# Row taps of pack 1 in turned rows, four products at a time, and other owners for two units' gating

**Profile.** How to read it: one execution, slowest core, us unless ns; L and a number is a source line. 1 busy time by engine, 2 the same in 40 slices (tenths; PEclk the granted TensorE clock), 3 DMA queues, 4 the chain that set the end, 5 groups by cost and what they waited for, 6 DMA issues and landing times.

```text
span 49.3 us, 1744 instructions
## 1 busy us (share of the span) xinstructions
PE 42.2 (86%) x686; PEld 33.3 (68%) x686; DVE 34.8 (71%) x119; ACT 17.1 (35%) x48; POOL 20.4 (41%) x47
## 2 busy tenths in 40 slices
PE   0799999598599999999995999999999679999600
PEld 0776589496368895839953866867878357999400
DVE  0203788979489899950649999779999486989600
ACT  4601754075330031305538043669365350100000
POOL 3790000000599980000000000896999879990000
PEclk9999999999999999999999999999999999999999
DMA  0397302323000000000000000000000000001551
GB/s 0 119 206 160 53 7 87 46 62 96 6 0 13 0 0 0 13 0 0 0 0 0 13 7 0 0 0 0 13 0 0 0 0 7 0 0 53 160 178 35
DMA packets 3541, 1.65 MB, mean 33 GB/s; under 512 B 2158, under 2 KB 3534, under 8 KB 3534
## 3 DMA queue, kind: packets, MB, share of 16 engines
q1 hardware_dynamic: 3486, 1.51, 12.2%
q10 hardware_dynamic: 48, 0.03, 0.2%
HBM read 1.02 MB, written 0.52 MB: 31 GB/s over the span
## 4 chain that ended last, share of the span: by engine, by line
PE 73%; DVE 10%; ACT 7%; issue 3%; POOL 1%; POOLq 0%; DVEq 0%; ACTq 0%
PE bank L979 13%; PE bank L896 12%; PE bank L998 11%; PE bank L846 11%; PE bank L921 5%; PE bank L957 4%; PE bank L829 4%; PE bank L876 3%; PE bank L1006 3%; PE bank L907 3%; PE bank L862 2%; DVE xn_tok L551 1%; DVE z_tok L594 1%; ACT p_copy L477 1%; DVE m_t L564 1%
## 5 line engine op out<-in xcount | busy, mean ns | idle before, releaser
L373 POOL TENSOR_TENSOR gated<-p_copy,gater 128x512 f32<-128x512 f32 x9 | 9.2, 1047 | 1.1 <-ACT p_copy L477 0.9
L979 PE MATMUL bank<-we,t 32*128 32x256 f32 x64 | 7.7, 399 | 0.8 <-ACT p_copy L477 0.8
L979 PEld LDWEIGHTS bank<-we,t 32*128 32x128 f32 x64 | 5.0, 184 | 2.6 <-issue 2.1
L346 POOL TENSOR_TENSOR q_sb<-xn,p_sb 128x240 f32<-128x240 f32 x4 | 2.8, 702 | 9.3 <-DVE z_tok L594 9.2
L896 PE MATMUL bank<-xn,m_t 32*32 32x240 f32 (+3 forms) x224 | 6.1, 353 | 0.6 <-DVE m_t L564 0.6
L477 ACT ACTIVATE p_copy<-bank 128x512 f32<-128x512 f32 x9 | 5.0, 593 | 3.6 <-PE bank L979 3.5
L846 PE MATMUL bank<-z_tok,xn_tok 32*32 32x224 f32 (+3 forms) x256 | 5.6, 311 | 0.6 <-DVE z_tok L594 0.6
L379 POOL TENSOR_TENSOR gate<-mix,w1st 128x128 f32<-128x128 f32 x2 | 0.8, 408 | 12.5 <-DVE mix L731 12.5
L998 PE MATMUL bank<-ident,gated 128*128 128x128 f32 x48 | 6.0, 275 | 0.0
L998 PEld LDWEIGHTS bank<-ident,gated 128*128 128x128 f32 x48 | 5.3, 141 | 0.7 <-POOL gated L373 0.3
L743 DVE TENSOR_TENSOR gated<-bank,gater 128x512 f32<-128x512 f32 x7 | 4.5, 685 | 1.6 <-PE bank L979 1.6
(11 more groups left out here) (106 smaller groups left out, 62.4 us busy)
## 6 DMA issues: line engine op xcount, KB each, us to landing
x_sb<-in_x_dram SPq DMA_DIRECT2D x2, 128.0 KB, 2.1
x_sb<-in_x_dram SPq DMA_DIRECT2D x1, 256.0 KB, 3.0
out_dram<-out_sb SPq DMA_DIRECT2D x2, 128.0 KB, 1.7
out_dram<-out_sb SPq DMA_DIRECT2D x2, 96.0 KB, 1.8
wr_sb<-in_L_ffn_expert_w_dram SPq DMA_DIRECT2D x4, 32.0 KB
p_sb<-in_L_conv_p_dram SPq DMA_DIRECT2D x1, 128.0 KB
w_sb<-in_L_conv_w_dram SPq DMA_DIRECT2D x1, 112.0 KB
w_sb<-in_L_conv_w_dram SPq DMA_DIRECT2D x1, 84.0 KB
```

The costliest lines, as they stand in the source:

```text
L373: pool.tensor_tensor(unit_slot(unit), p_copy[:, k, :, :, :], unit_gates(unit), ALU.mult).then_inc(s_srp, 1)
L979: ins = pe.matmul(product_bank(unit)[:, half * EC:(half + 1) * EC], t1[rows, p, half * TOK:(half + 1) * TOK], we[rows, :], start=True, sto ...
```

**Starting point.**

- median of 3 runs: 51.05 us (50.89 to 51.52)
- profiled execution: 51.09 us, span 49.3 us
- TensorE matmul busy: 42.2 us (86%)
- VectorE / GpSimd / ScalarE busy: 34.8 (71%) / 20.4 (41%) / 17.1 us (35%)
- chain that ended last: TensorE 73%, VectorE 10%, ScalarE 7%
- granted TensorE clock: full in all 40 slices
- gate product of one unit: GpSimd 1.05 us, VectorE 0.69 us

**Reference program.**

```
n  = layernorm over channels of x
t3 = p3 * (p2 * seven row shifts of n)             # (n, 224, 256)
t7 = conv of n with w7, 7 taps along a row         # (n, 224, 256)
t8 = n @ t3^T / 16;   t9 = t8 @ t7 / sqrt(224)     # attention without softmax
t6 = 3 depthwise taps, 3 rows apart, of roll(p4 * n, 1 column)
x  = x + t9 - t6
t  = x as 4096 tokens of 32
probs = softmax(layernorm(t) @ router_w + router_b);  top 2 of 8 experts, renormalised
out = t + sum over the 2 chosen of p * (t @ expert_w[e] + expert_b[e])
```

**Modification.** Pack 1's row taps come in turned rows. A second copy of x (`x_res`) and of the normalised pack 1 (`xn_res`) is made by DMA with partitions turned by 32, the second one issued by ScalarE. GpSimd and VectorE then make pack 1's taps where the column taps land, VectorE adds them, and pack 1's product with the identity goes; pack 3 keeps it. Pack 0's four units use banks 2 and 3 only, and units 2 and 3 are made between two parts of half 1's column taps. Packs 1 and 3 get their four products without a break. GpSimd gates unit 2 in place of unit 4; VectorE gates unit 4, and all its units after half 1's gates. ScalarE empties the combined weights after half 0's correlations, not before, and half 1's mixing product is split in two. In `expert_products`, which is unchanged, a unit waits for the unit that was last in its bank.

```
@@ -36,7 +36,7 @@
     QE = QUADS * E
 
 
-    POOL_UNITS = [0, 1, 3, 4, 5, 6, 7, 8, 9]
+    POOL_UNITS = [0, 1, 2, 3, 5, 6, 7, 8, 9]
     VECTOR_UNITS = [v for v in range(N) if v not in POOL_UNITS]
     SUM_ORDER = [0, 1, 2, 3, 4, 5, 6, 7]
     PAIRED = {2 * SH: "gpsimd", 2 * SH + 1: "gpsimd", 3 * SH: "vector", 3 * SH + 1: "vector"}
...
@@ -152,7 +155,7 @@
         ps_route = bank[6]
         ps_squares = [bank[2], bank[3]]
 
-        ps_p = [[bank[2 + n] for n in range(QUADS)] for _ in range(PACKS)]
+        ps_p = [[bank[2 + (n if p else n % 2)] for n in range(QUADS)] for p in range(PACKS)]
         ps_w = bank[7]
 
         def turn(p):
...
@@ -271,7 +276,10 @@
             return gated[:, p * SH:(p + 1) * SH, :, n, :]
 
         def wait_t1(engine, p):
-            engine.wait_ge(s_t1[p % PH], p // PH + 1)
+            if p < PACKS - 1:
+                engine.wait_ge(s_t1, p + 1)
+            else:
+                engine.wait_ge(s_t1a, 1)
 
         def group_of(p):
             return [g for g, (q, n) in enumerate(GROUPS) if q <= p < q + n][0]
...
@@ -342,10 +353,13 @@
                 pool.memset(rev[:, :, e:e + 1], float(E - e)).then_inc(s_rev, 1)
 
             def rolled(p):
-
-                pool.tensor_tensor(q_sb[:, p, :, 1:W], xn[:, p, :, 0:W - 1], p4_sb[:, :, 0:W - 1],
+                rows = xn[:, p, :, :]
+                if p == 1:
+                    pool.wait_ge(d_xn, 32)
+                    rows = xn_res[:, :, :]
+                pool.tensor_tensor(q_sb[:, p, :, 1:W], rows[:, :, 0:W - 1], p4_sb[:, :, 0:W - 1],
                                    ALU.mult).then_inc(s_q, 1)
-                pool.tensor_tensor(q_sb[:, p, :, 0:1], xn[:, p, :, W - 1:W], p4_sb[:, :, W - 1:W],
+                pool.tensor_tensor(q_sb[:, p, :, 0:1], rows[:, :, W - 1:W], p4_sb[:, :, W - 1:W],
                                    ALU.mult).then_inc(s_q, 1)
 
             def bias_weights():
...
@@ -381,10 +395,10 @@
                                    ALU.mult).then_inc(s_gate, 1)
 
             gates(0)
-            for unit in POOL_UNITS[:7]:
+            for unit in POOL_UNITS[:6]:
                 gate_products(unit)
             gates(1)
-            for unit in POOL_UNITS[7:]:
+            for unit in POOL_UNITS[6:]:
                 gate_products(unit)
             for t in range(SH):
                 paired_sum(pool, "gpsimd", 2 * SH + t)
...
@@ -420,6 +434,9 @@
             rstd_start1(0)
             squares(2)
             rstd_start1(1)
+            act.wait_ge(s_xn, 1)
+            act.dma_start(xn_res[C:128, :, :], xn[0:128 - C, 1, :, :]).then_inc(d_xn, 16)
+            act.dma_start(xn_res[0:C, :, :], xn[128 - C:128, 1, :, :]).then_inc(d_xn, 16)
 
             def weights_out():
 
...
@@ -443,16 +460,16 @@
                                ps_gt[1][0:KC[1], 0:PH * 128],
                                ACT.Copy, scale=p3_sb[0:KC[1], 1:2]).then_inc(s_gts, 1)
 
-            def second_pack(h):
-                p = h * PH + 1
+            def last_pack():
+                p = PACKS - 1
                 act.wait_ge(s_conv, p + 1)
-                act.activation(t1[:, p, :], ps_conv[p][:, 0:S], ACT.Copy).then_inc(s_t1[1], 1)
+                act.activation(t1[:, p, :], ps_conv[p][:, 0:S], ACT.Copy).then_inc(s_t1a, 1)
 
             def square2(p):
                 h, b = p // PH, p % PH
                 if h == 1:
 
-                    act.wait_ge(s_pcopy, b + 1)
+                    act.wait_ge(s_pcopy, b + 3)
                 act.wait_ge(s_small, SMALL_BANKS * h + b + 1)
                 act.activation(squared(h, b).rearrange("p (t n) c -> p t (n c)", n=QUADS),
                                small_centred(h, b), ACT.Square, scale=float(C) ** -0.5).then_inc(s_sq2, 1)
...
@@ -482,24 +499,25 @@
                 act.wait_ge(s_gtg, h + 1)
                 act.activation(gt_tok[:, h, :], ps_gate[h][:, 0:TOK], ACT.Copy).then_inc(s_gtok, 1)
 
-            weights_out()
             g_out(0)
             gt_out(0)
+            weights_out()
             g_out(1)
             gt_out(1)
-            second_pack(0)
             square2(0)
             square2(1)
             rstd_start2(0)
             for unit in POOL_UNITS[:2]:
                 product_copy(unit)
             second_weight(0)
-            second_pack(1)
+            for unit in POOL_UNITS[2:4]:
+                product_copy(unit)
+            last_pack()
             square2(2)
             square2(3)
             gates_out(0)
             rstd_start2(1)
-            for unit in POOL_UNITS[2:6]:
+            for unit in POOL_UNITS[4:6]:
                 product_copy(unit)
             second_weight(1)
             for unit in POOL_UNITS[6:]:
...
@@ -580,7 +598,7 @@
                 acc = xt6[:, p0:p1, o0 * W:o1 * W]
                 ins = dve.scalar_tensor_tensor(
                     acc, q_sb[:, p0:p1, o0 + off:o1 + off, :].rearrange("p i y w -> p i (y w)"), w6_sb[:, j:j + 1],
-                    x_sb[:, p0:p1, :] if j == 1 else acc, ALU.mult, ALU.add)
+                    acc if j != 1 else x_res[:, :, :] if h == 0 else x_sb[:, p0:p1, :], ALU.mult, ALU.add)
                 ins.then_inc(s_xt6, 1)
 
             def row_step(h, step):
...
@@ -595,11 +613,10 @@
                                   p2_tok[:, :].rearrange("p (o c) -> p o c", o=1).broadcast_to([128, b1 - b0, C]),
                                   ALU.mult).then_inc(s_zv, 1)
 
-            def first_pack(h):
-                p = h * PH
-                dve.wait_ge(s_xt6, COLS6 * (h + 1))
+            def t_added(p):
+                dve.wait_ge(s_xt6, COLS6 * (p // PH + 1))
                 dve.wait_ge(s_conv, p + 1)
-                dve.tensor_tensor(t1[:, p, :], ps_conv[p][:, 0:S], xt6[:, p, :], ALU.add).then_inc(s_t1[0], 1)
+                dve.tensor_tensor(t1[:, p, :], ps_conv[p][:, 0:S], xt6[:, p, :], ALU.add).then_inc(s_t1, 1)
 
             def wide(ap):
                 return ap.rearrange("p (g o) -> p g o", o=1).broadcast_to([*ap.shape, E])
...
@@ -774,29 +791,33 @@
             tokens_scaled(1)
             gt_out(0)
             to_channels(1)
+            m_turned(0)
             dve.wait_ge(d_w6, 16)
+            dve.wait_ge(d_res[0], 16)
+            dve.wait_ge(d_res[1], 32)
             row_step(0, 0)
-            m_turned(0)
             row_step(0, 1)
             row_step(0, 2)
-            for step in range(COLS6):
-                row_step(1, step)
+            row_step(1, 0)
             gt_out(1)
             def in_step(h, *steps):
                 for step in steps:
                     for f in (2 * h, 2 * h + 1):
                         step(f)
 
-            first_pack(0)
+            t_added(0)
+            t_added(1)
+            row_step(1, 1)
+            row_step(1, 2)
             square_sums2(0)
             square_sums2(1)
+            m_turned(1)
             deviations2(0)
             in_step(0, scaled_logits)
-            m_turned(1)
             in_step(0, logits, largest, below_largest, first_keys, first_key)
             in_step(0, first_choice, without_first, second_largest, second_equals, second_keys, second_key,
                     second_choice)
-            first_pack(1)
+            t_added(2)
             in_step(0, mixed_second)
             first_weights(0)
             in_step(0, mixed)
...
@@ -804,7 +825,6 @@
             in_step(0, scaled_gates)
             square_sums2(2)
             square_sums2(3)
-            gate_products(VECTOR_UNITS[0])
             deviations2(1)
             in_step(1, scaled_logits, logits, largest, below_largest, first_keys, first_key, first_choice,
                     without_first, second_largest, second_equals, second_keys, second_key, second_choice,
...
@@ -813,7 +833,7 @@
             in_step(1, mixed)
             scaled_weights(1)
             in_step(1, scaled_gates)
-            for unit in VECTOR_UNITS[1:]:
+            for unit in VECTOR_UNITS:
                 gate_products(unit)
             finish(0)
             paired_sum(dve, "vector", 3 * SH)
...
@@ -864,20 +884,21 @@
                                            ident2[:, back:back + 128])
                     ins.then_inc(s_gtp, 1)
 
-            def mixed_weights(h):
+            def mixed_weights(h, parts=range(2)):
                 pe.wait_ge(d_w7, 32)
                 if h == 0:
                     pe.wait_ge(s_wrc, QUADS + 1)
                 else:
                     pe.wait_ge(s_mt, h)
-                for a in range(2):
+                for a in parts:
                     pe.wait_ge((s_gtv, s_gts)[a], h + 1)
                     for i in range(PH):
                         ins = pe.matmul(ps_m[:, i * TAPS * C:(i + 1) * TAPS * C],
                                         gt_sb[0:KC[a], h, a, i, :, :].rearrange("m n c -> m (n c)"),
                                         w7_sb[0:KC[a], a, :],
                                         start=(a == 0 and i == 0), stop=(a == 1 and i == PH - 1))
-                ins.then_inc(s_m, 1)
```

(33 more changed lines are left out.)

**Forecast.** TensorE was taken to bound the stretch, with 73% of the chain of waits. 51.05 + 0.7 (half 1's gates) + 1.5 (VectorE's order and pack 3) = 53.25; predicted 53.2 us, 8 in 10 within 51.9 to 54.1.

**Outcome.** Change in run time: +3.9%.

The changed kernel takes 53.26 and 53.29 us where the kernel before takes 51.28 us (median of 4): ratio 1.039, 95% interval 1.024 to 1.054. In the one shown, that lasted nearly seven microseconds near the end; until 41.5 us its clock is full and its rows compare with those of before.

A forecast was written before the change was run, and what follows sets the result against it.

The forecast's parts named there:

- a draw: Half 0's mixing product: about 0.75 us lost to late-emptied weights, 0.63 to 0.70 us regained from pack 1's dropped identity product.
- about 0.7 us later: Half 1's routing and gates: two pack 0 products amid its taps cost 1.13 us, delaying them about 0.7 us.
- the 0.55 that the forecast allowed at most: Pause before half 1's taps: splitting and earlier turning of its mixing product close most, worth at most 0.55 us.
- 1.3 us later against the gates: VectorE behind half 1's gates: unit 4, then pack 2's products, come before units 10 and 11, which start 1.3 us later.
- 0.2 us more at pack 3: VectorE's wait for pack 3: some 0.4 us longer, less 0.2 us of slack before its first sum.
- about 1.1 us less twice: Whole packs on TensorE: cost about 1.1 us less, twice.
- fall into idle time: Whole packs' saving of about 1.1 us twice comes before the forecast waits, so TensorE only idles more.

**Why the prediction was right on the time, and where its terms were off.**

The change made the kernel 2.0 us slower, 53.28 us against 51.28, and the forecast was 53.2 us.

The main cause is the order of VectorE's list together with a bank that is used again. The products of unit 4, the first image of pack 1, are done on TensorE by 35.0 us (33.85 + 1.15) and half 0's gates are there, but VectorE gates unit 4 only at 38.89, behind half 1's routing. Pack 2's first unit writes into the same bank, so TensorE stood idle for 1.65 us and began pack 2 at 39.72 us in place of 37.90. In the kernel before, ScalarE had copied units 3 to 5 out of their banks by 34.92 us (33.12 + 1.80, below), so that bank was free long ahead of need. The forecast had named this wait. The kernel before, with only the owners of units 2 and 4 changed that way, took 52.77 us against 51.29, 1.5 us more, and the changed kernel with unit 4 on GpSimd and unit 9 on VectorE took 52.12 us, 1.15 us less than the change. The Trainium skill, "PSUM — Partial Sum Buffer", section "Engine vs sequencer instructions", says "ScalarE/VectorE/GpSimdE queues are strict FIFO"; this trace agrees, with 3.9 us between unit 4's products and its gating.

Lines that the points rest on, the kernel before:

```profile
31.48 0.97 DVE L624 TENSOR_REDUCE ss<-bank 128x8 f32<-128x256 f32 x2
...
32.79 0.69 DVE L743 TENSOR_TENSOR gated<-bank,gater 128x512 f32<-128x512 f32 x1 [0.35 <-PE bank L979]
...
33.12 1.80 ACT L477 ACTIVATE p_copy<-bank 128x512 f32<-128x512 f32 x3
...
33.40 0.16 DVE L629 SCALAR_TENSOR_TENSOR w<-ss,bank 128x16 f32<-128x16 f32 x1
```

The changed kernel:

```profile
31.92 6.08 POOL L387 TENSOR_TENSOR gated<-p_copy,gater 128x512 f32<-128x512 f32 x6 [0.15 <-DVE gater L754]
...
32.02 0.97 DVE L641 TENSOR_REDUCE ss<-bank 128x8 f32<-128x256 f32 x2
...
33.78 0.17 DVE L646 SCALAR_TENSOR_TENSOR w<-ss,bank 128x16 f32<-128x16 f32 x1 [0.79 <-ACT bank L483]
```

Point by point:

- **The weights emptied late against the dropped identity product, "a draw".** Right. The product that mixes the taps of half 0 was forecast for 15.15 us and began at 15.05 in place of 14.40, and the column taps of half 0 ended at 22.11, just where the identity product had ended before. But the draw hid a loss that could be had back: with the weights emptied first and the turned copy issued by SyncE in the changed kernel, it began at 14.39 and the time fell by 0.7 us, to 52.55.
- **Half 1's gates "about 0.7 us later".** The term was too large: 38.97 against 38.58, 0.39 us. Half 1's taps began 0.68 us earlier (25.94, not 26.62), a little more than the 0.55 that the forecast allowed at most; with the two products among them, half 1's router products (the small ones behind the taps) came 0.54 us later (30.74, not 30.20). The forecast left out that VectorE no longer gates unit 2 (0.69 us) between half 1's square sums and what follows: that stretch went from 1.92 us (31.48 to 33.40) to 1.76 (32.02 to 33.78), and 0.54 less 0.16 is 0.38. In the kernel with the owners alone changed the stretch took 1.76 us too (31.25 to 33.01).
- **VectorE's next units behind unit 4 "1.3 us later against the gates", and 0.2 us more at pack 3.** The mechanism was the forecast one, the first part was too small: units 10 and 11 began 2.20 us after the gates (41.17 less 38.97) in place of 0.63, 1.57 us more. Of this, 0.3 us is that pack 2's four products took 1.47 us in place of 1.15, also in the kernel with the owners alone changed; ScalarE's copies that free the other banks had ended by 37.74, so why they took longer stays open. The 0.2 us is not shown: the one trace of the changed kernel has the clock at half there. VectorE's wait for pack 3 was 0.59 us before, 0.95 with unit 4 on GpSimd and 0.43 with the owners alone changed; and 0.39 and 1.57 already make up the 2.0 us lost.
- **Whole packs save "about 1.1 us less twice" and "fall into idle time".** Right that nothing of it shows in the time, but the saving came once, not twice. Two products of a pack took 1.13 us and four took 1.15, so TensorE saved about 1.1 us on pack 1. The Trainium skill, "TensorE: Matmul & The Clock Gate", section "Part 3: Packing small matmuls — row/col tiling", has matmuls on different row groups of the array run at the same time, and these two rows agree. But pack 1's products were through at 35.0, and the first expert sum began only at 36.13 (36.00 before): GpSimd now gates four units of pack 0, each 1.05 us, and starts at 31.92, not 31.38. Pack 3's products come behind the wait for unit 4 (41.59 us), not before it, and no saving on them shows: at full clock, with unit 4 on GpSimd, the four, listed without a break, took 2.50 us where they took 1.95 before, as they wait for banks that are freed one after another.

That 53.2 came so near is in part luck. Two misses of about 0.3 us, one in each direction, met in the sum, and the sum began with 51.05 us where the kernel before took 51.28 beside the change: the forecast loss was 2.2 us, the measured one 2.0.

The parts add up. With unit 4 on GpSimd, unit 9 on VectorE, the weights emptied first and the turned copy issued by SyncE, the changed kernel took 51.2 us, 1.0006 (0.997 to 1.004) of the kernel before: the two hold the whole loss, 1.15 and 0.7 us taken singly and 2.1 together.

**What to carry to other kernels.**

When a buffer is used in turn, the place of its emptying in the emptier's list counts, not that engine's busy share: here a bank that a ScalarE copy had freed early came to wait for a VectorE gating of 0.68 us behind the routing, 3.9 us after its product, and held up TensorE by 1.65 us. Before units are dealt out anew, look for each buffer at who writes it next and when. Passes saved on the busiest engine are worth nothing until whatever it meets next (here GpSimd's fourth unit, and VectorE's gating behind the routing) also comes earlier.

**What the runs showed of the hardware.**

The clock of TensorE was full in the whole execution of before. In the profiled execution of the change it stood at half (1.2 GHz, not 2.4) from 42.4 to 49.2 us. It fell 2.7 us after the end of the pause of 1.65 us, with pauses of 0.59 and 1.13 us ahead of that. Windows of that execution, without their header: stretch, length, busy time of TensorE, its weight loads, VectorE, ScalarE and GpSimd with counts, granted clock, DMA share, GB/s.

```profile
30.00:41.50 11.50, 8.07 (x76) 6.21 (x68) 8.49 (x50) 5.15 (x15) 7.91 (x9) 1.00 0.01 1
41.50:48.00 6.50, 6.41 (x32) 5.39 (x33) 3.44 (x6) 0.60 (x2) 4.55 (x4) 0.57 0.00 1
48.00:52.00 4.00, 3.43 (x26) 3.19 (x24) 2.74 (x5) 0.00 (x0) 0.00 (x0) 0.84 0.24 72
```

Sixteen matmuls of expert sums took 3.68 us at 44.58 us, where sixteen took 1.94 at 36.13; the two executions of the change with a mean clock of 0.937, this one among them, took 56.2 us, 2.9 us more than the other two. The profile with the weights emptied first has the same pause (1.64 us) and the same fall, at 0.50 from 40.9 to 47.4 us; the profile with unit 4 on GpSimd has no such pause and keeps the full clock; the one with the owners alone changed has a pause of 1.18 us and keeps it too. Where no trace was kept, one of four executions with the owners alone changed had a mean clock of 0.937, and one of ten with unit 4 on GpSimd and the weights emptied first had 0.967, though its kernel's trace has no pause of 1.65 us. So the fall goes with the pause in half the executions of two kernels, but that the pause brings it on is not shown: why the clock falls in some executions and not in others was not tried.
